# Two score steps of the next element issued in the tail, copies of transposed probabilities moved to ScalarE, squares of queries and keys summed there head by head

**Profiler page.** One profiled execution on the slowest core, in us unless ns is written; L12 is line 12 of the kernel. 1 busy time (PEld: TensorE's weight loads), 2 busy tenths in 40 slices (PEclk: granted clock), 3 DMA queues, 4 the chain that ended last, 5 costly groups with the idle time before them and its releaser, 6 DMA issues.

```text
span 3929.1 us, 79077 instructions
## 1 busy us (share of the span) xinstructions
PE 3401.4 (87%) x29449; PEld 2281.7 (58%) x29449; DVE 2842.7 (72%) x6189; ACT 1990.4 (51%) x4561; POOL 985.5 (25%) x1246
## 2 busy tenths in 40 slices
PE   3989889898888989889898988989889898988976
PEld 1556566566556656566565556656566565556654
DVE  5667776777777777776777777777776777777654
ACT  1545455464555546455464555546455464555522
POOL 4050410505023050411505023050411505023010
PEclk8999999999999999999999999999999999999976
DMA  2000000000000000000000000000000000000000
GB/s 66 1 28 2 23 10 15 18 2 28 4 23 10 6 26 2 23 10 15 17 2 28 4 23 9 7 25 2 23 10 15 17 2 28 4 23 7 7 19 3
DMA packets 53318, 57.34 MB, mean 15 GB/s; under 512 B 8848, under 2 KB 35280, under 8 KB 52944
## 3 DMA queue, kind: packets, MB, share of 16 engines
q1 hardware_dynamic: 52944, 52.30, 4.4%
HBM read 47.56 MB, written 4.72 MB: 13 GB/s over the span
## 4 chain that ended last, share of the span: by engine, by line
PE 51%; DVE 30%; issue 10%; ACT 6%; POOL 2%; DVEq 0%; DMA 0%; POOLq 0%; ACTq 0%
PE PS L1030 9%; PE PS L1055 8%; PE PS L1037 8%; DVE NMX L788 4%; PE PS L1192 3%; PE PS L1166 3%; PE PS L1115 3%; DVE WATT L895 2%; ACT ATT L572 2%; PE PS L1080 2%; PE PS L1177 2%; DVE ATT L811 2%; DVE MX L892 2%; DVE ATT L813 2%; PE PS L1230 2%
## 5 line engine op out<-in xcount | busy, mean ns | idle before, releaser
L572 ACT ACTIVATE ATT<-PS,NMX 128x512 f32<-128x512 f32 x1024 | 694.0, 683 | 549.8 <-DVE NMX L788 545.2
L788 DVE TENSOR_REDUCE NMX<-PS 128x1 f32<-128x512 f32 x1024 | 653.0, 679 | 326.4 <-PE PS L1030 325.2
L1037 PEld LDWEIGHTS PS<-ID,ATT 128*128 128x128 f32 x4096 | 449.4, 144 | 495.9 <-issue 444.8
L1037 PE MATMUL PS<-ID,ATT 128*128 128x128 f32 x4096 | 588.0, 285 | 88.8 <-ACT CXT L557 54.4
L1030 PE MATMUL PS<-QKT 64*128 64x512 f32 x2048 | 589.7, 654 | 84.8 <-ACT ATT L572 78.8
L499 POOL COPY GSIL<-REC 128x512 f32<-128x512 f32 x128 | 78.5, 613 | 2122.2 <-DVE REC L785 2122.2
L1055 PE MATMUL PS<-ATT,VE 128*64 128x128 f32 x8192 | 557.8, 278 | 7.5 <-DVE CXT L780 7.5
L1055 PEld LDWEIGHTS PS<-ATT,VE 128*64 128x64 f32 x8192 | 441.9, 138 | 60.7 <-issue 57.1
L648 ACT ACTIVATE WATT<-WATT 128x512 f32<-128x512 f32 x256 | 161.5, 631 | 450.4 <-DVE WATT L895 325.4
L796 DVE COPY ATT<-PS 128x512 f32<-128x512 f32 x512 | 349.3, 682 | 36.6 <-PE PS L1037 35.1
L580 ACT ACTIVATE ATT<-PS 128x512 f32<-128x512 f32 x512 | 303.8, 594 | 0.0
(11 more groups left out here) (190 smaller groups left out, 5680.7 us busy)
## 6 DMA issues: line engine op xcount, KB each, us to landing
X<-in_x SPq DMA_DIRECT2D x32, 256.0 KB, 2.9
X<-weights SPq DMA_DIRECT2D x64, 128.0 KB, 2.9
XN<-weights SPq DMA_DIRECT2D x64, 128.0 KB, 2.9
GSIL<-weights SPq DMA_DIRECT2D x64, 128.0 KB, 2.9
R<-weights SPq DMA_DIRECT2D x64, 128.0 KB, 2.9
out<-X1B SPq DMA_DIRECT2D x16, 256.0 KB, 2.4
WQKV<-in_wqkv SPq DMA_DIRECT2D x1, 768.0 KB, 4.4
WG<-in_wg_t SPq DMA_DIRECT2D x1, 576.0 KB, 5.7
```

What stands on the lines that cost most here:

```text
L572: act.activation(PR[:, u % NP, :], PS[:, plan.bank("scores", u), :], ACT.Exp, bias=NMX[:, u:u + 1], accum_out=SUM[:, u:u + 1]).then_inc(s. ...
L788: dv.tensor_reduce(NMX[:, u:u + 1], PS[:, plan.bank("scores", u), :], AX.X, ALU.max, negate=True).then_inc(s.neg_max, 1)
L1037: last = pe.transpose(PS[:, bank, k * P:(k + 1) * P], PR[:, v % NP, k * P:(k + 1) * P], ID[:, :])
```

**Old kernel.**

| what | value |
|---|---|
| profiled execution, its span | 3931.28 us, 3929.1 us |
| one pass (a line of the quantisation to the same line one pass later, 1899.65 to 2135.15) | 235.5 us |
| TensorE busy | 3401.4 us (87%) |
| VectorE busy | 2842.7 us (72%) |
| ScalarE busy | 1990.4 us (51%) |
| GpSimd busy | 985.5 us (25%) |
| chain that ended last | TensorE 51%, VectorE 30%, issue 10%, ScalarE 6% |

**Task.**

```python
xn = _layernorm(x)
q = _rms_norm((xn @ Wq.T).reshape(b, l, 16, 64), q_norm_w)   # mean of squares over 64
k = _rms_norm((xn @ Wk.T).reshape(b, l, 4, 64), k_norm_w)
...
q = concat([q[:, :, :1], q_img * cos + _rotate_half(q_img) * sin])   # k alike
scores = einsum('bhqd,bhkd->bhqk', q, repeat(k, 4))
attn = softmax(scores)
s = einsum('bhqk,bhkd->bhqd', attn, repeat(v, 4)) @ Wo.T
x = x + s * silu(moe(xn))
# layer 1 follows: x = x + s1 * g1
```

**Modification.** Three edits. (1) Score steps 0 and 1 of the next element are issued in tail slots 49 and 51 of the pass before (scores of both, transposes of the first), with two more moves of layer 1 each; the pass then starts at slot 2. (2) In the 16 steps in which layer 1 runs its windows, both copies of transposed probabilities are on ScalarE; elsewhere they alternate as before. (3) ScalarE squares each of the five heads of a projection by itself and sums it with `accum_out`; VectorE's reduction is gone. Projection banks are now freed after the two rotary products have read them, not after their sum.

```diff
 def evac_on_act(u):
-    return u % 2 == 0
+    return u % 2 == 0 or 0 <= u // 2 + LAG_T - (len(EARLY) + LEAD // 2) < PAIRS
...
+LEAD = 10
+EARLY = {FIRST + 16: 0, FIRST + 18: 1}
...
-        def both(layer0, layer1):
...
+        def program(layer0, layer1):
...
+            heads = [layer0(plan) if plan.main or plan.ahead else None for plan in passes]
+            for i, plan in enumerate(passes):
+                head, tail = heads[i], layer1(plan) if plan.second else None
+                n = len(EARLY) if plan.main else 0
+                while head is not None or tail is not None:
+                    step = halves(head) if head is not None else iter(())
+                    if n < STEPS:
+                        tail = moved(tail)
+                        head = None if next(step, OVER) == OVER else head
+                        tail = moved(tail)
+                        next(step, None)
+                    else:
+                        head = None if next(step, OVER) == OVER else head
+                        next(step, None)
+                        tail = moved(tail)
+                    if n in EARLY and plan.ahead:
+                        step = halves(heads[i + 1])
+                        tail = moved(tail)
+                        next(step)
+                        tail = moved(tail)
+                        next(step, None)
+                    n += 1
...
-                            act.activation(SQ[:, i, :, :],
-                                           PS[:, bank, 0:GH * DH].rearrange("p (h d) -> p h d", d=DH), ACT.Square)
+                            if p >= 4:
+                                act.wait_ge(s.rstd_qk, past.rstd_qk + p // 2 - 1)
+                            for h in range(GH):
+                                last = act.activation(SQ[:, i, h, :], PS[:, bank, h * DH:(h + 1) * DH], ACT.Square,
+                                                      accum_out=SS[:, p % 4, h:h + 1])
+                            last.then_inc(s.sumsq, 1)
...
-                            if p >= 4:
-                                dv.wait_ge(s.rstd_qk, past.rstd_qk + p // 2 - 1)
-                            dv.tensor_reduce(SS[:, p % 4, :], SQ[:, i, :, :], AX.X, ALU.add).then_inc(s.sumsq, 1)
...
-                            ch.link(dv.tensor_tensor(T2.rearrange("p h (c d) -> p h c d", c=2),
+                            dv.tensor_tensor(T2.rearrange("p h (c d) -> p h c d", c=2),
                                              ps.rearrange("p (h c d) -> p h c d", c=2, d=DH // 2)[:, :, ::-1, :],
-                                             SIN[:, t, :, :].rearrange("p h (c d) -> p h c d", c=2), ALU.mult))
+                                             SIN[:, t, :, :].rearrange("p h (c d) -> p h c d", c=2), ALU.mult)\
+                                .then_inc(s.rope_read, 1)
+                            ch.wait()
+                            dv.wait_ge(s.rope_read, past.rope_read + p + 1)
                             dv.tensor_tensor(T1[:, p % 4, 0:GH, :], T1[:, p % 4, 0:GH, :], T2, ALU.add)\
                                 .then_inc(s.rope_parts, 1)
...
                     elif kind == "proj":
-                        pe.wait_ge(s.rope_parts, past.rope_parts + i + 1)
+                        pe.wait_ge(s.rope_read, past.rope_read + i + 1)
```

More of the change, by code:

```diff
@@ L30 @@
 NW = 8
-PAIRS = NW * QUAD // 2
 FF = 4 * HID
@@ L37 @@
 UNITS = H * NT
+PAIRS = NW * QUAD // 2
 GU = REP * NT
@@ L106 @@
 AHEAD = dict(x_loaded=16, ln_var=1, ln_rstd=1, ln_done=1, xt_psum=1, xt_ready=1, xnt_ready=1, logit_psum=1, logit_exp=1,
-             proj_psum=KV * NT, v_ready=KV * NT, sumsq=KV * NT, rope_parts=KV * NT, rstd_qk=KV * NT // 2,
+             proj_psum=KV * NT, v_ready=KV * NT, sumsq=KV * NT, rope_read=KV * NT, rope_parts=KV * NT, rstd_qk=KV * NT // 2,
              qn_ready=KV * NT, turned_psum=KV * NT, turned_copied=KV * NT)
@@ L129, in __init__, with claim @@
         self.uses = uses
[L130 to L148, removed]
+    def claim(self, n):
+        uses = self.uses
+        if self.main and n in SUMS:
+            uses.append((self.index, "sums", SUMS[n]))
+        if self.ahead and n == XTURN:
+            uses.append((self.index, "xn", 0))
+        if self.main and n < STEPS:
+            uses += [(self.index, "scores", 2 * n), (self.index, "scores", 2 * n + 1)]
+        if self.main and 0 <= n - LAG_T < STEPS:
+            uses += [(self.index, "probs", 2 * (n - LAG_T)), (self.index, "probs", 2 * (n - LAG_T) + 1)]
+        if self.main and n == WEIGHTS:
+            uses.append((self.index, "weights", 0))
+        if n in self.turn:
+            uses.append((self.index, "turned", self.turn[n]))
+        if n in self.proj:
+            uses.append((self.index, "proj", self.proj[n]))
+        if self.main and n in MOE:
+            uses += [(self.index, "gate", MOE[n]), (self.index, "up", MOE[n])]
+        if self.ahead and n == LOGIT:
+            uses.append((self.index, "logits", 0))
     def bank(self, kind, i):
@@ L158, in plans @@
     uses, some = [], lambda b: b if 0 <= b < B else None
-    return [Plan(i, past, uses, some(i - 1), some(i), some(i - 2)) for i in range(B + 2)]
-LEAD = 10
+    passes = [Plan(i, past, uses, some(i - 1), some(i), some(i - 2)) for i in range(B + 2)]
+    for i, plan in enumerate(passes):
+        for n in range(len(EARLY) if plan.main else 0, SLOTS_A):
+            plan.claim(n)
+            if n in EARLY and plan.ahead:
+                passes[i + 1].claim(EARLY[n])
+    return passes
 OCOL = QUAD * WIN
@@ L256, in build @@
             ln_var ln_rstd ln_done xt_psum xt_ready xnt_ready logit_psum logit_exp
-            proj_psum v_ready sumsq rope_parts rstd_qk qn_ready
+            proj_psum v_ready sumsq rope_read rope_parts rstd_qk qn_ready
             turned_psum turned_copied
@@ L393, in _, with halves, moved @@
                 last.then_inc(s.w_psum, 1)
-        def both(layer0, layer1):
[L399 to L413, removed]
+        def program(layer0, layer1):
+            def halves(part):
+                said = next(part, OVER)
+                yield said
+                if said == MID:
+                    next(part)
+            def moved(part):
+                return None if part is None or next(part, OVER) == OVER else part
+            heads = [layer0(plan) if plan.main or plan.ahead else None for plan in passes]
+            for i, plan in enumerate(passes):
+                head, tail = heads[i], layer1(plan) if plan.second else None
[11 more added lines that the diff above has]
+                        tail = moved(tail)
+                    if n in EARLY and plan.ahead:
+                        step = halves(heads[i + 1])
[4 more added lines that the diff above has]
+                    n += 1
         passes = plans()
@@ L544, in layer1 @@
                     yield
-                for plan in passes:
-                    both(layer0(plan) if plan.main or plan.ahead else None, layer1(plan) if plan.second else None)
+                program(layer0, layer1)
             @block.scalar
```

**After the run.** Change in run time: -1.5%.

The changed kernel takes 3872.96 us (median of four runs, 3868.59 to 3877.33), against 3930.39 us before: a ratio of 0.9854, 95% interval 0.9843 to 0.9866. It is 57 us faster, 1.5%; 150 us were forecast, and the time lies above the range.

The account below looks back on a forecast made before the run. TensorE was taken to bound the score steps, and a loop across engines the tail. Early steps 5, copies 2 and squares 3 us made 10 us per element, some 150 us over about 15.5 elements: 3780 us, range 3705 to 3865.

Parts of the forecast that it names:

- Five microseconds of idle and low clock come back at the start of each element: Start of the next element: of 5.3 us TensorE idle time plus what the low clock adds, 5 us back per element.
- The early matmuls only move into the output projection: Tail: the early steps' matmuls are not removed but move into the output projection, where TensorE is already full.
- The clock's loss comes back: Start of the next element: TensorE's granted clock averages 0.84; its loss is counted within the 5 us back per element.
- Squares: 3 us: Tail projections: VectorE loses 16 reductions of 0.485 us, the loop stays level, some layer-1 work moves later; 3 us per element.
- The price on ScalarE: Tail projections: five squares with readouts add by estimate 0.5 us for readouts and some 0.2 us for starts per projection.
- The strongest way to the slower side: Tail: squares and readouts serial at 0.4 us per head, 14 us lost per element, about 3990 us; slower given chance 0.08.
- The late slots: Later in the tail: slots that TensorE sets, into which some layer-1 work moves; part of the squares' 3 us.
- Copies: 2 us: Window steps: sixteen copies of 0.68 us leave VectorE for ScalarE, ending the wait only in some steps; 2 us per element.
- The terms add up to 10 us: Whole element: early steps 5 us, copies 2 us and squares 3 us sum to 10 us of 235.5.
- the early term: Start of the next element: three steps in flight give TensorE work during residual and layer norms; 5 us per element.

**Why the prediction was wrong in size, though right in direction.**

Stretches are told here by the starts of VectorE's instructions, as means over ten elements; the tail's projections are numbered 0 to 15.

The main cause of the measured outcome: in each element the two score steps issued early, with the four layer-1 moves that went into the tail with them, take 10.2 us off the score steps after the windows (60.6 to 50.5 us), but they add 7.1 us to the tail from projection 9 to the residual that ends layer 0 (27.1 to 34.1 us, held against the same kernel without early steps) and 1.9 us to the windows. That leaves 1.2 us per element, where 5 us were forecast. The early steps are worth 27 us in all (3900.2 us without them, 3873.0 with), some 9 of them in the last element alone, which starts two steps ahead and has no early steps in its own tail. They also hang on the summed squares: early steps and copies with the reduction back on VectorE brought only 5 us (3924.5 us).

**Five microseconds of idle and low clock come back at the start of each element.** This is the step that failed. TensorE's idle time there was filled, as the prediction said: 18.9 of 22 us busy against 16.7, granted clock 1.00 against 0.84. But the stretch did not get shorter: from the residual to the first window of layer 1 it took 27.06 us before and 26.82 after. What the filled idle time and the clock gave back, a longer row of work on VectorE took. The chain of waits before (start, length, engine and line):

```profile
1921.91 0.70 DVE GSIL L839
...
1925.12 1.02 POOL RSTD L467
...
1926.16 1.39 DVE XN L716 x4
...
1928.86 0.59 DVE NMX L788
...
1931.06 2.08 PE PS L1030 x4
1933.14 1.90 PE PS L1037 x8
```

VectorE, with GpSimd's part, holds this chain for 7.5 us, from 1921.91 to 1929.45. Behind it come ScalarE and, from 1931.06 us, TensorE at a granted clock of 0.50 (from 1930 to 1935 us): 2.08 and 1.90 us for what takes it 1.06 and 1.02 us a little later. The same chain in the changed kernel:

```profile
1898.88 0.60 DVE GSIL L869
...
1899.51 0.70 DVE X L871
...
1900.35 0.88 DVE ST L738 x4
...
1901.63 1.17 DVE NMX L818 x2
1902.81 0.60 DVE ATT L826
1903.40 1.03 DVE XN L746 x4
...
1904.46 0.88 DVE ST L738 x4
...
1905.75 1.17 DVE NMX L818 x2
1906.92 0.60 DVE ATT L826
1907.52 1.64 DVE XL L746 x4
...
1909.38 0.57 DVE NMX L818
```

Residual, statistics, norm, statistics and norm stand in one row with the maxima and copies of the score steps between them, and VectorE holds the chain for 11.1 us, to 1909.95; TensorE follows from 1912.6 us on. That VectorE sets this part is shown by a run, too: with the second early step's maxima and copy moved behind the residual, into this stretch, it grew to 29.1 us. Idle time of TensorE in a part that another engine sets is not time to be had back. What was won came elsewhere, in the late score steps. Of those 10.2 us, two steps fewer account for 5.4 (with the moves kept in the score steps this stage took 55.3 us) and the pushed-back moves for 4.1 (56.5 us with the push alone); neither alone made the kernel clearly faster (3899.7 us, and 3894 to 3930 us, beside 3900.2 us with neither).

**The early matmuls only move into the output projection.** Too cheap. About 3.1 us per element are their matmuls (1.06 for each step's scores and about 1.0 for one set of transposes by the starts, at the full clock). The trace shows three costs besides. The moves pushed back bring the quantisation of layer 1 to its end later, and TensorE waits 2.27 us for it (0.69 before). Behind that wait its clock is low in about half of the elements, where the scores of the first early step took 2.01 us and the stretch from projection 15 to the residual 18.4 us; it took 16.8 us in the others. And the residual was put behind the second early step on VectorE and began 2.9 us after the output projection's last matmul. Taken apart, against the kernel with neither, the early steps alone add 3.6 us to the tail from projection 9 on (30.7 us) and the moves alone 3.9 us (30.9 us). The Trainium skill, "TensorE: Matmul & The Clock Gate", section "Architectural detail: the array is 16× 32×32, not 1× 128×128", calls the queue of VectorE a strict FIFO; the trace agrees, the residual product starting at 1898.80 us, behind the copy of 1898.20 us. With the second early step moved behind the residual and nothing else, the time was 3845.9 us, 27 us less. The order itself accounts for 0.5 us per element at the full clock, 1.0 us as a mean; the rest is clock, 1.3 us of it in the windows. Why the clock no longer fell there is open.

**The clock's loss comes back.** It moved. The mean granted clock was 0.962 before and 0.965 after. One low stretch among the tail's projections stayed (0.69 from 1875 to 1880 us before, 0.81 from 1855 to 1864 us after). The one at the start of each element is gone, but others came: one in the late score steps of many elements (0.82 from 2030 to 2035 us), and one that falls either behind the wait at the tail's end (0.89 over the 16 us from 1884 to 1900) or in the windows of the next element (0.83 over the 20 us from 2155 to 2175), where the windows then take 79.1 us and not 75.9. So elements of 229.8 and 234.6 us stand side by side in one execution.

**Squares: 3 us.** The size came out: with the reduction back on VectorE the kernel took 3924.5 us, 51.5 us or 3.3 us per element more (some of it clock, 0.957 against 0.965). The price on ScalarE, forecast at 0.7 us more per projection, was right. The timeline of ScalarE, square and value copy, before and then in the changed kernel:

```profile
2125.81 0.44 ACT L599 ACTIVATE SQ<-PS 128x320 f32<-128x320 f32 x1 [1.70 <-PE PS L1080]
2126.14 0.22 ACT L604 ACTIVATE VE<-PS 128x64 f32<-128x64 f32 x1
```

```profile
1875.51 0.22 ACT L629 ACTIVATE SQ<-PS 128x64 f32<-128x64 f32 x1 [0.16 <-PE PS L1109]
1875.63 0.19 ACT L629 ACTIVATION_READ_ACCUMULATOR SQ<-PS 128x1 f32 x1
1875.72 0.22 ACT L629 ACTIVATE SQ<-PS 128x64 f32<-128x64 f32 x1
...
1876.51 0.25 ACT L635 ACTIVATE VE<-PS 128x64 f32<-128x64 f32 x1
```

Five squares with readouts take 1.00 us by the starts; the one square before took 0.33 us. The strongest way to the slower side, 0.4 us a head, is thus out. But the reason was incomplete, and that the size came out is in part luck. The late slots, which the prediction gave to TensorE, are indeed TensorE's without the early steps: projection 9 to 15 took 19.64 us before and 19.69 us with all but the early steps changed, so there the lighter VectorE shows no gain. With the early steps the moves pushed back put more of the quantisation into these slots on VectorE, and there the lighter VectorE counts: it shortens projection 9 to 15 from 18.66 to 16.47 us, and TensorE's wait for the quantisation from 3.29 to 2.27 us. No run has the squares alone.

**Copies: 2 us.** The way was right, the size somewhat high: the windows took 1.2 us more with the copies split, 77.1 against 75.9 us in elements whose clock stays full there, and without early steps 76.5 (the kernel before) against 75.2 us. The mean over all elements was 79.0 against 77.2 us, as the clock fell in more of them. The whole kernel was 3902.3 us with the copies split, a rough value.

**The terms add up to 10 us.** They do not. Taking out the squares, the early steps or the copies alone costs 51.5, 27.2 and 29.4 us (the last a rough value), 108 together, while all three bring only 57. Squares and copies without early steps bring 30 us; early steps and copies without the squares 5 us. Of the 93 us between forecast and result, about 50 are the early term (5 us forecast, about 1.8 measured with the last element's share, 15.5 times), and the rest is that the terms hang together.

Left open: projection 0 to 9 is 1.1 to 2.0 us shorter than before in every changed version, 1.5 us with the reduction back too, so the squares do not do it. The earlier release of the projection banks may; it was not tried by itself.

**What to carry to other kernels.**

Before idle time is counted as a gain, ask which engine sets the length of that stretch: filling the idle time of an engine that only waits there moves work but not the end, and what is put in can lengthen the row of the engine that sets it. Work put ahead of its turn on one engine stands in the queues of all the others too; look at what comes right behind it on each, above all at an instruction that starts the next long chain. Terms of one change that lighten and load the same engine in the same slots are not independent: price them together, or take each out alone and see whether the parts add up.

**What was not expected of the hardware.**

A kernel's elements, equal in program, were not equal in time once TensorE's low-clock stretches no longer fell at one fixed place: most took 229.8 or 234.6 us in the changed kernel, often in turn, while before ten in the middle all took 235.3 to 235.5. Two equal stretches between windows took 5.9 and 4.6 us at the full clock, and 7.2 and 6.6 us in the elements where the clock fell. The edits of single parts moved the mean granted clock of the profiled execution between 0.957 and 0.973, which is as large as some of the effects sought here.
